# Modulation products between the first lane's score tiles, and four reorderings beside the second lane's attention

## The edit

In `first_G` the four groups of small products that make the modulation columns (`mod_cols`) move from between the probability transposes of lane 0 to between its score tiles. In `Q_beside_G` the first three tiles take a new order, in which only VectorE's part differs: the queries are rotated before the squares are summed, the keys after. The fourth probability transpose of lane 1 goes behind `q_turn` of tile 0. `q_fin` of tile 3 goes into the first `S`, behind the minima of the first two head pairs. For tiles 2 and 3 of the first pass the addition that ends the rotation of the keys moves from GpSimd to VectorE. GpSimd's gating of lane 1's values waits for lane 0's second norm.

```diff
--- before.py
+++ after.py
@@ -336,6 +336,7 @@
 
             p["q_proj"] = lambda o, t: (p["q_proj_q"](o, t), p["q_proj_k"](o, t), p["q_sum"](o, t), p["q_proj_v"](o, t))
             p["q_rot"] = lambda o, t: (p["q_rot_q"](o, t), p["q_rot_k"](o, t))
+            p["q_proj_turn"] = lambda o, t: (p["q_proj_q"](o, t), p["q_proj_k"](o, t), p["q_proj_v"](o, t), p["q_rot_q"](o, t), p["q_sum"](o, t), p["q_rot_k"](o, t))
             if "g_pT" not in own:
                 p["g_pT"] = lambda g: [p["g_pT_tile"](g, t) for t in range(T)]
             return p
@@ -353,12 +354,12 @@
             p["g_ln"](1)
             p["g_proj"](0)
             p["w_split"]()
-            p["g_score"](0, 0, T)
+            for t in range(T):
+                p["g_score"](0, t, t + 1)
+                p["mod_cols"](1 + t)
             p["g_sim"](0, 0, T)
             p["w_low"]()
-            for t in range(T):
-                p["g_pT_tile"](0, t)
-                p["mod_cols"](1 + t)
+            p["g_pT"](0)
             p["mod_gates"]()
             p["g_turn"](1)
             p["g_pv"](0, 0)
@@ -378,19 +379,18 @@
             p["q_load"](o)
             p["g_score"](g, 1, 3)
             p["g_sim"](g, 0, 2)
-            p["q_proj"](o, 0)
-            p["q_rot"](o, 0)
+            p["q_proj_turn"](o, 0)
             p["g_score"](g, 3, T)
             p["g_sim"](g, 2, T)
             p["q_fin"](o, 0)
-            p["q_proj"](o, 1)
-            p["q_rot"](o, 1)
-            p["g_pT"](g)
+            p["q_proj_turn"](o, 1)
+            for t in range(T - 1):
+                p["g_pT_tile"](g, t)
             p["q_turn"](o, 0)
+            p["g_pT_tile"](g, T - 1)
             p["g_pv"](g, 0)
             p["q_fin"](o, 1)
-            p["q_proj"](o, 2)
-            p["q_rot"](o, 2)
+            p["q_proj_turn"](o, 2)
             p["g_out"](g, 0)
             p["q_turn"](o, 1)
             p["q_fin"](o, 2)
@@ -399,7 +399,6 @@
             p["g_pv"](g, 1)
             p["g_out"](g, 1)
             p["q_turn"](o, 2)
-            p["q_fin"](o, 3)
 
         def Q_beside_F(p, o, f):
 
@@ -1428,6 +1427,9 @@
 
             def q_rot_k(o, t):
                 rotate(o, t, (1,))
+                if o == 0 and t >= 2:
+                    dve.wait_ge(rot_ready, nth(o, 8, 2 * t + 2))
+                    dve.tensor_tensor(rot[:, t % 2, 1], rot[:, t % 2, 1], sine[:, 1], ALU.add).then_inc(ksum_ready, 1)
                 dve.wait_ge(rot_ready, nth(o, 8, 2 * t + 1))
                 dve.tensor_tensor(rot[:, t % 2, 0], rot[:, t % 2, 0], (first_sine if o and t == 0 else sine)[:, 0], ALU.add).then_inc(q_ready, 1)
 
@@ -1483,6 +1485,8 @@
             def S(o):
 
                 for n in range(NSIM + LAG_V + 1):
+                    if o == 0 and n == 2:
+                        q_fin(0, T - 1)
                     if n < NSIM:
                         mask_min(o, n)
                     if 2 <= n < NSIM + 2:
@@ -1693,6 +1697,7 @@
 
                 v = g_v[g]
                 pool.wait_ge(g_v_ready, nth_g(g, 4, 4))
+                pool.wait_ge(g_ln2, nth_g(0, 4, 4))
                 by_tile(v, v, row(g, 0), ALU.mult).then_inc(v_gated, 1)
 
             def g_stats(g):
@@ -1720,6 +1725,8 @@
 
             def q_rot_k(o, t):
 
+                if o == 0 and t >= 2:
+                    return
                 pool.wait_ge(rot_ready, nth(o, 8, 2 * t + 2))
                 pool.tensor_tensor(rot[:, t % 2, 1], rot[:, t % 2, 1], (first_sine if o and t == 0 else sine)[:, 1], ALU.add).then_inc(ksum_ready, 1)
                 if o == t == 0:
```

## What the kernel has to compute

```python
mod = (_silu(L0_c) @ L0_wmod).reshape(L0_c.shape[0], 6, 1, -1)
sa, ca, ga, sb, cb, gb = ...
ga = (2 * (ga >= 0) - 1) * jnp.maximum(jnp.abs(ga), 0.25)     # gb likewise
h = _layernorm(x) * (1 + ca) + sa
x = x + ga * attention(h)            # 512 tokens, width 256, one head
h = _layernorm(x) * (1 + cb) + sb
x = x + gb * two_layers(h)

def _layer(x, ...):                  # each of the two layers
    q, k, v = split(shift_token(x) @ wqkv)          # 8 heads of 64
    q, k = rotary_xpos(l2norm(q) * qs, l2norm(k) * ksc)
    x = x + local_attention(q, k, v) @ wo           # windows of 128
    h = layernorm(shift_token(x)) * lg + lb
    a, g = split(h @ w1 + b1)
    return x + (a * gelu(g)) @ w2 + b2
```

## Where the time went without the edit

| | us |
|---|---|
| median of 3 executions (lowest to highest) | 434.02 (426.38 to 435.34) |
| the profiled execution, its own time | 426.38 |
| its span on the slowest core, core 1 | 424.3 |
| spans of the other cores | 419.6 to 421.9 |
| TensorE busy, share of the span | 395.0, 93% |
| VectorE busy | 297.8, 70% |
| ScalarE busy | 220.1, 52% |
| GpSimd busy | 172.6, 41% |

### Profiler output for the unedited kernel

The page is one execution under the profiler, slowest core; times in us unless marked ns, Lnnn a source line. Parts: engine busy times, 40 slices in busy tenths (PEclk is TensorE's granted clock), DMA queues, the critical chain, the costliest instruction groups (busy, mean ns, idle before and its releaser), DMA issues.

```text
span 424.3 us, 7003 instructions; the slowest of 8 cores (419.6 to 424.3 us)
## 1 busy us (share of the span) xinstructions
PE 395.0 (93%) x2424; PEld 306.6 (72%) x2424; DVE 297.8 (70%) x891; ACT 220.1 (52%) x543; POOL 172.6 (41%) x190
## 2 busy tenths in 40 slices
PE   5999998989788998999999999999998998998896
PEld 2966874677467886777798777778986775787784
DVE  3225768769888699776976888688499778844543
ACT  1145222443699437348972563799437358843320
POOL 1010548666200899610624587133059610000390
PEclk9589899999769999999999999999999999999999
DMA  5954411000100004000040100004100000000011
GB/s 162 280 123 116 133 51 49 1 2 1 50 2 1 14 14 149 2 0 2 0 138 16 57 2 0 0 2 119 62 12 2 1 0 2 2 12 9 6 51 49
DMA packets 22195, 17.96 MB, mean 42 GB/s; under 512 B 9932, under 2 KB 20112, under 8 KB 22160
## 3 DMA queue, kind: packets, MB, share of 16 engines
q1 hardware_dynamic: 22160, 17.52, 13.7%
HBM read 14.37 MB, written 2.10 MB: 39 GB/s over the span
## 4 chain that ended last, share of the span: by engine, by line
PE 59%; DVE 21%; DMA 6%; POOL 5%; issue 5%; ACT 3%; SPq 1%; DVEq 0%; POOLq 0%; ACTq 0%
PE bank L977 9%; PE bank L999 9%; PE bank L869 6%; PE bank L853 6%; PE bank L806 5%; PE bank L936 4%; PE bank L885 4%; DMA half_shift<-f 4%; PE bank L772 3%; DVE share_b L1440 2%; POOL rn L1719 2%; DVE ss L1405 2%; PE bank L718 2%; DVE share_a L1452 2%; DMA f<-in_L_attn_w_k_dram 2%
## 5 line engine op out<-in xcount | busy, mean ns | idle before, releaser
L806 PE MATMUL bank<-wqkv_sb,hTq 128*128 128x512 f32 x288 | 72.1, 400 | 2.2 <-DVE share_b L1422 1.7
L977 PE MATMUL bank<-hTf,w_sb 128*128 128x512 f32 (+1 forms) x330 | 66.7, 353 | 3.4 <-DVE hTf L1396 1.5
L1120 ACT ACTIVATE share_a<-share_a,lowest 128x256 f32<-128x256 f32 (+1 forms) x128 | 60.2, 473 | 11.7 <-DVE lowest L1452 11.4
L806 PEld LDWEIGHTS bank<-wqkv_sb,hTq 128*128 128x128 f32 x288 | 52.7, 188 | 16.6 <-DVE share_b L1422 3.8
L977 PEld LDWEIGHTS bank<-hTf,w_sb 128*128 128x128 f32 x330 | 52.5, 189 | 14.3 <-DVE hTf L1396 3.2
L1452 DVE CUSTOM_DVE_ANT_0 share_a<-bank,mask 128x256 f32<-128x256 f32 (+1 forms) x128 | 44.2, 385 | 12.6 <-PE bank L853 12.1
L1719 POOL TENSOR_TENSOR rn<-ss,minus_half 128x16 f32<-128x16 f32 x16 | 46.9, 2931 | 1.3
L1465 DVE TENSOR_SCALAR share_a<-share_a,rs 128x256 f32<-128x256 f32 (+1 forms) x128 | 42.5, 375 | 2.3
L869 PE MATMUL bank<-ident,share_a 128*128 128x128 f32 x224 | 37.8, 292 | 5.1 <-ACT share_b L1130 3.5
L869 PEld LDWEIGHTS bank<-ident,share_a 128*128 128x128 f32 x224 | 25.6, 145 | 19.1 <-issue 9.6
L1605 POOL TENSOR_TENSOR rstd<-mv,eps_t 128x2 f32<-128x2 f32 (+1 forms) x12 | 2.4, 196 | 90.3 <-DVEq L1548 65.8
(11 more groups left out here) (179 smaller groups left out, 763.0 us busy)
## 6 DMA issues: line engine op xcount, KB each, us to landing
w_st<-in_L_ffn_wqkv_dram SPq DMA_DIRECT2D x2, 1536.0 KB, 10.6
w_st<-in_L_ffn_w_dram SPq DMA_DIRECT2D x4, 640.0 KB, 4.4
w_sb<-in_L_ffn_w_dram SPq DMA_DIRECT2D x2, 640.0 KB
x<-in_L_attn_x_dram SPq DMA_DIRECT2D x2, 512.0 KB, 6.8
share_a<-in_L_wmod_dram SPq DMA_DIRECT2D x1, 1024.0 KB, 12.2
x_spill<-x SPq DMA_DIRECT2D x2, 512.0 KB, 2.9
attn_wT<-in_L_ffn_wo_dram SPq DMA_DIRECT2D x2, 512.0 KB, 4.9
w_st<-x_spill SPq DMA_DIRECT2D x2, 512.0 KB, 4.8
```

Of the source, the lines that this page charges most:

```text
L806: last = pe.matmul(ps[j][:], hTq[:, a, c, tile(t)], wqkv_sb[:, b, c, j * INNER:(j + 1) * INNER], start=(n == 0), stop=(n == len(TERMS) - 1))
L977: last = pe.matmul(w1_bank(o, k)[:, 0:width], w1_sb[:, b, q, at:at + P], hTf[:, a, q, tokens], start=(n == 0), stop=(n == len(TERMS) - 1))
L1120: act.activation(keys, keys, ACT.Exp, bias=lowest[:, k:k + 1], scale=-1.0, accum_out=sums[:, k:k + 1]).then_inc(exp_ready, 1)
```

## On the chip

The kernel now needs 1.1% less time.

| | before | with the change |
|---|---|---|
| median of 12 executions (lowest to highest), us | 433.72 (423.69 to 435.45) | 421.03 (419.55 to 432.47) |
| ratio to the kernel before, with its 95% interval | | 0.9894 (0.9857 to 0.9931) |
| profiled execution: its own time, span of the slowest core, us | 426.38, 424.3 | 419.99, 418.2 |
| profiled execution: median span of a core, us | 420.4 | 415.5 |
| mean span of a core, with its standard error (162 and 92 cores), us | 419.95 ± 0.18 | 416.48 ± 0.18 |

The mean span before is taken over 27 executions, that with the change over 12.

What follows compares the result with a forecast made beforehand. It took VectorE to bound the path beside lane 1, then VectorE, ScalarE and a half-clock TensorE together. From the profiled 426.38 us, 1.2 + 1.2 + 0.5 = 2.9 us less gave 423.5 us, range 419 to 432.

Steps and rivals of the forecast that it cites:

- The base: Whole kernel: the summed gain of 2.9 us is taken from the profiled 426.38 us, giving 423.5 us.
- The small products: Lane 0's stage: moving them adds and removes no TensorE work, counted zero; up to 1.3 us back left to the range.
- The norm of lane 0 without GpSimd's gating beside it: Lane 0's second norm, beside lane 1: holding GpSimd's gating back takes it from 2.59 us towards 1.38 us, gaining 1.2 us.
- The tail: End of the stage: additions fit under GpSimd's power, first minima fill VectorE's wait; net 1.2 us at local attention's start.
- Rotating before summing: End of the stage: delays early tiles' power by up to 1.2 us, starts TensorE's next projection about 1 us sooner.
- The clock behind the tail: Behind the local attention's start: a shorter gap may shorten TensorE's half-clock dip, given 0.5 us.
- After 130 us: Rest of the kernel: nothing changes, and what is gained before is kept.

## Afterwards

### Why the prediction was right in its direction and wrong in its size

The measured gain is 1.06% with an interval from 0.69% to 1.43%, or 4.5 us (2.9 to 6.1 us). About half of the 2.28 us gained on the path up to the second pass has one cause: VectorE, not GpSimd, adds the rotated keys of tiles 2 and 3, so that the addition no longer stands between GpSimd's power and VectorE's multiplication. With the additions on GpSimd and the last tile's multiplication ahead of the minima again, the second pass of the kernel began 1.16 us later and the mean span of a core rose from 416.5 to 419.4 us; with only the order put back, it stayed at 416.6 us.

- The base is the step that failed. The prediction added up 2.9 us and took them from 426.38 us, the time of the profiled execution, to get 423.5 us. The median of the kernel before was 434.02 us, so that the number forecasts 10.5 us, 2.4%, against that median, while its own sum is 0.7%. The measured 1.06% is less than half of the first, and 4.5 us are 1.6 times the sum. Like is compared with like by the mean of 425.4 us of the undisturbed executions before: from there the change reached 420.9 us. The time before and the time after have to be of the same kind; a sum of waits says a difference and not a time.
- The small products, counted as zero with up to 1.3 us in the range. On a core at full clock they cost 0.6 us (22.66 us instead of 22.05 us from the first score to lane 1's query product), because a score tile with its small products takes 2.61 us, where the two took 1.72 and 0.79 us apart, and the later transposes wait 0.20 us for the exponential. Against that the 3.4 us at half clock (1.2 instead of 2.4 GHz), which lengthened that stretch to 23.72 us on four of eight cores, is gone from all. With this part alone added to the kernel before, the ratio was 0.9989 (0.9937 to 1.004). Zero was right in the time, but by luck: a cost that the prediction put at nothing and a gain that it left to its range cancel.
- The norm of lane 0 without GpSimd's gating beside it, 1.2 us, was right at its place and too large at the end. It fell from 2.59 to 1.38 us, and the stretch around it from 10.22 to 9.01 us. But the gating now runs beside VectorE's writing of the activations that the projections read, which went from 1.58 to 1.87 us, and the stretch to the first projection grew from 4.48 to 4.76 us. With the gating put back beside the norm, the kernel reached the second pass 0.72 us later. The Trainium skill, SBUF — State Buffer, section "SBUF: two separate sides", says that VectorE and GpSimd share one pair of ports as an exclusive lock, so that for certain VectorE operations one engine blocks while the other works; that agrees with the norm's 2.59 us beside the gating and 1.38 us without it.
- The tail, the additions moved to VectorE with the first minima ahead of the last multiplication, 1.2 us, was right in size and half wrong in its reasons. Without the addition behind the power the first scores of the local attention came 1.1 us sooner (32.84 instead of 33.95 us behind the first projection) and the second pass 1.16 us sooner. The prediction also had the first minima fill VectorE's wait for the last power. With the addition on VectorE there is no such wait left: in the kernel with the old order of the minima the power ended at 100.14 us and VectorE arrived at 100.89 us. The new order has the minima 1.1 us sooner and the transposes of the last tile 0.8 us later; with the old one the second pass began no later and the mean span was the same, so it brings nothing that was measured.
- Rotating before summing was taken for part of that 1.2 us, with projections about 1 us sooner. They were, by 1.5 us at tile 1 and 1.2 us at tile 3; but tile 2 gave 1.3 us back, since TensorE now waits for the keys' rotation behind the sum and GpSimd's power starts later. With the squares summed first again for tiles 0 to 2 the second pass was only 0.17 us later.
- The clock behind the tail, 0.5 us, came out near its number, but its reason is not shown. From the end of the last multiplication to the second pass it took 32.84 us before and 32.20 us with the change, with 10.2 and 6.8 us at half clock on the median core; a part of this is the minima of two head pairs, which stand ahead of the multiplication now. The prediction had the shorter gap shorten the dip. But the kernel before with only the small products moved kept the old gap and had 3.4 us at half clock and 32.43 us there. So the dip shortens without a shorter gap, and the 0.5 us were in part luck.
- After 130 us, the prediction said, nothing changes. A late dip in the clock was rarer with the change, as told below.

The parts undone one by one give 0.72, 0.17 and 1.16 us, together 2.05 us of the 2.28 us between lane 1's query product and the second pass. Not undone alone was the fourth transpose behind `q_turn`; the missing 0.2 us may be its, but two profiled executions with the same code in this stretch differed by 0.4 us at the second pass, so that neither this nor the 0.17 us is clear of chance. The half-clock stretch that went from four of eight cores adds 0.2 us to the median and more to the slowest core, which had it. So the path explains about 2.5 us of the 3.5 us by which the mean core got shorter. The mean spans can't share out the rest part by part: with one part undone they rose by 0.5, 1.8, 0.8 and 2.9 us, together 6 us and more than the 3.5 us.

What stays open is the last microsecond. A half-clock stretch of 3.4 us late in the kernel, which adds 1.7 us to a core, was on four of eight cores before (320 us behind the first score on three, 354 us on one), here core 0,

```profile
core 0: us, PE busy (x) PEld busy (x) DVE busy (x) ACT busy (x) POOL busy (x), PEclk, DMA share, GB/s
348.00:354.00 6.00, 4.97 (x21) 3.28 (x22) 3.20 (x16) 3.08 (x13) 0.00 (x0) 0.72 0.01 3
```

and on two of eight with the change; over the profiled executions it was on 13 of 24 cores of the kernels with the addition on GpSimd and on 6 of 32 of those with it on VectorE. That would be worth 0.6 us. Nothing in the change touches that place, and whether the earlier work shifts it or these are the cores that chance picked wasn't settled. Over all executions the mean granted clock of a core was 0.976 before and 0.982 with the change, which makes about 20.0 and 15.1 us at half clock (an estimate: twice the missing share of the clock, times the span). With the tail put back it was 0.977. So the changed kernel spends some 5 us less at half clock, more than the two cores with the late dip explain. But the kernel before with the small products alone moved had 0.982 too, and its mean core was only 0.6 us shorter. Less time at half clock goes with the gain, then, and the waits account for most of it: between these two kernels of the same mean clock lie 2.9 ± 0.4 us.

### What to carry to other kernels

An elementwise step that stands behind a slow operation on the same engine belongs on the engine that waits for both, if it fits beside the slow one: here 0.69 us under a power of 2.93 us instead of 1.30 us behind it. Reorderings around that step, the minima first or the sum later, move waits from one tile to the next and are worth what is left at the end of the whole stretch, not what the first tile shows. And a forecast is a difference: state it against executions of the same kind as the measured ones.

### What was not expected of the hardware

- A half-clock stretch can come while TensorE is busy all the time. In the kernel before, core 1 was busy for 6.40 of 6.40 us from 40.4 to 46.8 us, with products of 2 columns and transposes of 128 columns, and the clock then went to half for 3.4 us from 45.8 us; with the same small products spread between score tiles of 512 columns, none of 44 compared cores had it, against 4 of 12 with the old order. That the order removes it is likely and not certain, since the changed kernel with the old order had it on none of its four.
- Whether a core has such a stretch differs between cores that run the same program at the same point: in the kernel before four of eight at 12 us behind the first score, and four of eight in the last pass. The Trainium skill, TensorE: Matmul & The Clock Gate, section "What's actually happening", says that the activity is watched in windows that run free and are not reset when a kernel starts; by that rule a core is hit or missed by how its work falls into them, and the spread over the cores agrees.
- GpSimd's power of only 16 elements per partition took 2.93 us, more than twice its addition of 512 (1.30 us).
